# Attention over a graph: the probabilities turned in 32x32 blocks on VectorE, and mixed by 32-row tiles on TensorE

### Which function is being tuned?

```python
q = (x @ Wq + bq).reshape(bs, n, 8, 64)      # k and v likewise
logits = einsum('bqhd,bkhd->bhqk', q, k) / sqrt(64)
logits = where(adj[:, None] > 0, logits, -1e9)
attn = softmax(logits, axis=-1)
out = einsum('bhqk,bkhd->bqhd', attn, v).reshape(bs, n, 512) @ Wo + bo
result = layernorm(x + relu(out))            # no scale or shift
```

### What was edited?

The probabilities are no longer turned by TensorE. VectorE turns each 32x32 block of a 128x1024 block in place of its position (one instruction per head), so that the four groups of 32 partitions hold keys of different blocks; TensorE mixes with 32-row tiles, four groups of rows times two heads, each group of rows into its own PSUM bank, four query tiles at a time, and ScalarE's copy puts the columns back in order. v is stored in blocks to suit. In a step VectorE takes the maximum of one head of the next step and turns that head of this one, then the other head. A batch is gone through in two halves of four query tiles; the mixing of a unit (one pair, four tiles) is cut into three chunks, in three of four slots. The ring of probabilities has two buffers instead of four. The inverse of the sums, the low part of the split and the residual move to GpSimd, the bias to a product with ones, the clipping to ScalarE.

```diff
+BLK = 32
+KB = P // BLK
+FJ = N // BLK
...
-                    sp.dma_start(v_all[one(b), tile * P:(tile + 1) * P, :].rearrange("o p n -> p (o n)"),
-                                 out_v[:, tile % V_RING, :]).then_inc(v_out[tile % V_RING], 16)
+                    for a in range(KB):
+                        sp.dma_start(v_all[one(b), :, :, KB * tile + a, :].rearrange("o g c d -> c (o g) d"),
+                                     out_v[a * BLK:(a + 1) * BLK, tile % V_RING, :].rearrange("c (g d) -> c g d", g=PAIRS)
+                                     ).then_inc(v_out[tile % V_RING], 16)
...
+    HALVES = 2
+    T = 4
+    UNITS = HALVES * PAIRS
+    STEPS = UNITS * T
+    CHUNKS = ((0, 11), (11, 22), (22, FJ))
+    NC = len(CHUNKS)
+    AHEAD = 2
+    RING = 2
...
     def out_slot(o):
-        return o // QT * STEPS + 30 + 11 * (o % QT) // 7
+        return o // T * (STEPS // HALVES) + 23 + T * (o % T)
...
+        v_block = sb("v_block", [P, FJ, P], F32)
+        prob_t = sb("prob_t", [P, 2, 2, FJ, T, BLK], F32)
...
+        score = [ctx.enter_context(nc.psum_tensor(f"score{n}", [P, N], F32)) for n in range(2)]
+        mixed = ctx.enter_context(nc.psum_tensor("mixed", [P, KB, HALF], F32))
+        outp = mixed[:, 0, :]
...
@@ gpsimd @@
             def normalise(r, t, head):
                 if head == 0:
+                    until(pool, exped, r, TILES, 2 * (t + 1))
+                    nc.gpsimd.tensor_tensor(row_inv[:, t % RING, :], row_sum[:, t % RING, :], neg_one[:, :], ALU.pow
+                                            ).then_inc(inverted, 1)
                     until(pool, inverted, r, STEPS, t + 1)
...
+                nc.gpsimd.tensor_scalar(part, part, inv, 1.0, ALU.mult, ALU.mult).then_inc(normed, 1)
...
@@ tensor @@
-            def turn(r, t, head):
...
+            def mix(r, u, c):
+                until(pe, v_in[c], r, UNITS * KB * 16, (u + 1) * KB * 16)
+                if c == 0:
+                    until(pe, turned, r, TILES, (u + 1) * 2 * T)
+                    until(pe, att_kept, r, UNITS, u)
+                for j in range(*CHUNKS[c]):
+                    for i in range(KB):
+                        rows = slice(i * BLK, (i + 1) * BLK)
+                        for head in range(2):
+                            cols = slice(head * HD, (head + 1) * HD)
+                            last = nc.tensor.matmul(mixed[cols, i, 0:T * BLK], v_block[rows, j, cols],
+                                                    prob_t[rows, u % 2, head, j, :, :].rearrange("p t r -> p (t r)"),
+                                                    start=j == 0, stop=j == FJ - 1)
+                last.then_inc(part_mixed, 1)
...
             def slot(r, t):
                 if there(r, t + AHEAD, STEPS):
                     scores(r, t + AHEAD)
+                u, c = t // T - 1, t % T
+                if c < NC and there(r, u, UNITS):
...
+                    mix(r, u, c)
                 for o in outs_of(r, t):
                     project_out(r, o)
...
@@ scalar @@
             def slot(r, t):
+                if there(r, t + 1, STEPS):
+                    exponential(r, t + 1, 0)
+                u = t // T - 1
+                if t % T == NC and there(r, u, UNITS):
+                    keep_att(r, u)
+                for o in outs_of(r, t, 1):
+                    clip(r, o)
+                if there(r, t + 1, STEPS):
+                    exponential(r, t + 1, 1)
+                for o in outs_of(r, t, -1):
+                    split_high(r, o)
...
@@ vector @@
-                until(dve, transposed, r, 2 * TILES, 2 * (2 * (t - RING) + head + 1))
+                until(dve, turned, r, TILES, 2 * (t - RING) + head + 1)
...
+            def turn(r, t, head):
+                until(dve, normed, r, TILES, 2 * t + head + 1)
+                u = t // T
+                if t % T == 0 and head == 0:
+                    until(dve, part_mixed, r, UNITS * NC, (u - 1) * NC)
+                nc.vector.transpose(prob_t[:, u % 2, head, :, t % T, :],
+                                    prob[:, t % RING, head, :].rearrange("p (j c) -> p j c", j=FJ)
+                                    ).then_inc(turned, 1)
...
             def slot(r, t):
                 for head in range(2):
+                    if there(r, t + 1, STEPS):
+                        mask_and_max(r, t + 1, head)
                     if t >= 0 and there(r, t, STEPS):
-                        keep_high(r, t, head)
-                    if there(r, t + AHEAD, STEPS):
-                        mask_and_max(r, t + AHEAD, head)
+                        turn(r, t, head)
...
+                for o in outs_of(r, t, 3):
+                    moments(r, o)
```

More of the change, by code:

```diff
@@ L264, in empty @@
                 else:
-                    until(dve, v_out[tile % V_RING], r, 16 * ROUND * QT // V_RING,
-                          16 + 16 * ((par * QT + tile) // V_RING))
+                    until(dve, v_out[tile % V_RING], r, KB * 16 * ROUND * QT // V_RING,
+                          KB * 16 + KB * 16 * ((par * QT + tile) // V_RING))
                     until(dve, filled, r, ROUND * ITEMS, par * ITEMS + n + 1)
@@ L320, in masks_of @@
     def masks_of(r, t, shift=0):
-        return [n for n in range(QT) if mask_slot(n) + shift == t] if r is not LAST else []
+        return [n for n in range(QT + 1 if r is not LAST else QT // HALVES) if T * n + 1 + shift == t]
     def rounds(engine, slot):
@@ L333, in there, with q_tile @@
         return not (r is FIRST and n < 0) and not (r is LAST and n >= per)
+    def q_tile(t):
+        t %= STEPS
+        return t // (T * PAIRS) * T + t % T
     with ExitStack() as ctx:
@@ L368, in attend @@
         inv_std = sb("inv_std", [P, 1], F32)
[L370 to L373, removed]
+        wo_raw = att[:, 0, :, :]
+        bias_raw = att[:, 1, 0, :]
+        score = [ctx.enter_context(nc.psum_tensor(f"score{n}", [P, N], F32)) for n in range(2)]
+        mixed = ctx.enter_context(nc.psum_tensor("mixed", [P, KB, HALF], F32))
+        outp = mixed[:, 0, :]
         wo_in = sem("wo_in")
         bias_in = sem("bias_o_in")
+        consts = sem("consts")
         wo_hi_done = sem("wo_hi_done")
         wo_lo_done = sem("wo_lo_done")
-        ident_zero = sem("ident_zero")
-        ident_done = sem("ident_done")
         qk_in = [sem(f"qk_in{n}") for n in range(2)]
-        v_in = [sem(f"v_in{n}") for n in range(2)]
+        v_in = [sem(f"v_in{n}") for n in range(NC)]
         adj_in_done = [sem(f"adj_in_done{n}") for n in range(2)]
@@ L385, in attend @@
         edges_made = sem("edges_made")
+        first_made = sem("first_made")
         masks_made = sem("masks_made")
@@ L413, in _, with load_qk, load_v @@
         def _(sp):
-            def load_qk(r, g):
-                until(sp, scored, r, STEPS, (g - 1) * QT)
+            def load_qk(r, u):
+                b, half, g = r + u // UNITS, u % UNITS // PAIRS, u % PAIRS
+                until(sp, scored, r, STEPS, (u - 1) * T)
                 sp.nop(nofuse=True)
[L417 to L422, removed]
+                sp.dma_start(q_part[:, u % 2, :, :].bitcast(F32),
+                             qk_all[one(b), g, :, QH:QL + 1, half * T * P:(half + 1) * T * P]
+                             .rearrange("o p w n -> p (o w) n")).then_inc(qk_in[u % 2], 16)
+                sp.dma_start(k_part[:, u % 2, :, :].bitcast(F32),
+                             qk_all[one(b), g, :, KH:KL + 1, :].rearrange("o p w n -> p (o w) n")
+                             ).then_inc(qk_in[u % 2], 16)
+            def load_v(r, u, c):
+                b, g = r + u // UNITS, u % PAIRS
+                lo, hi = CHUNKS[c]
+                until(sp, part_mixed, r, UNITS * NC, (u - 1) * NC + c + 1)
                 sp.nop(nofuse=True)
[L424 to L427, removed]
+                for i in range(KB):
+                    sp.dma_start(v_block[i * BLK:(i + 1) * BLK, lo:hi, :],
+                                 v_all[one(b), g, :, lo:hi, :].rearrange("o c j d -> c (o j) d")
+                                 ).then_inc(v_in[c], 16)
             def load_adj(r, n):
-                until(sp, masks_made, r, QT, n - 1)
+                if r is FIRST and n < T + 2:
+                    if n > 1:
+                        sp.wait_ge(first_made, n - 1)
+                else:
+                    until(sp, masks_made, r, QT, n - 1 - T)
                 sp.nop(nofuse=True)
@@ L444, in _ @@
             load_qk(FIRST, 0)
-            for n in range(QT):
+            sp.dma_start(wo_raw, wo.rearrange("(g p) n -> p g n", p=P)).then_inc(wo_in, 16)
+            sp.dma_start(bias_raw, bo.rearrange("(a n) -> a n", a=1).to_broadcast([P, D])).then_inc(bias_in, 16)
+            for n in range(T):
                 load_adj(FIRST, n)
-                if n == 3:
-                    load_v(FIRST, 0)
+            for c in range(NC):
+                load_v(FIRST, 0, c)
             load_qk(FIRST, 1)
```

(130 more changed lines are left out.)

146 lines of the change are left out of this document (51 added, 95 removed).

### What did one profiled run look like?

The page is one execution under the profiler, slowest core; times in us unless marked ns, Lnnn a source line. Parts: engine busy times, 40 slices in busy tenths (PEclk is TensorE's granted clock), DMA queues, the critical chain, the costliest instruction groups (busy, mean ns, idle before and its releaser), DMA issues.

```text
span 4481.5 us, 83622 instructions
## 1 busy us (share of the span) xinstructions
PE 4326.9 (97%) x28672; PEld 3125.9 (70%) x28672; DVE 2659.7 (59%) x4780; ACT 2107.7 (47%) x3621; POOL 1618.1 (36%) x1783
## 2 busy tenths in 40 slices
PE   8999999998999999999999999999999999999998
PEld 6888888886666666666666666666666666666665
DVE  3333333332767676767666666767676767676765
ACT  2122122121655564646465555555564646465653
POOL 0000000000454544545454545454544545454543
PEclk9999999999999999999999999999999999999999
DMA  6455455454322322223222223222322223222221
GB/s 213 172 194 197 171 194 197 171 194 169 111 95 95 107 74 100 86 92 111 68 107 78 95 76 105 83 93 95 107 74 100 90 88 111 72 102 78 95 85 34
DMA packets 239890, 513.26 MB, mean 115 GB/s; under 512 B 16000, under 2 KB 81536, under 8 KB 231296
## 3 DMA queue, kind: packets, MB, share of 16 engines
q1 hardware_dynamic: 239488, 508.10, 32.4%
HBM read 306.71 MB, written 201.33 MB: 113 GB/s over the span
## 4 chain that ended last, share of the span: by engine, by line
PE 64%; DVE 9%; issue 2%; DVEq 0%; DMA 0%; ACT 0%; POOL 0%; POOLq 0%
PE mixed L571 22%; PE turned L556 20%; PE score L543 14%; PE outp L585 9%; DVE z L691 2%; DVE prob_t L677 2%; DVE stats L697 2%; DVE z L694 2%; DVE prob L664 0%; DVE mean_var L700 0%; DMA qk<-qk_all 0%; DVE row_inv L671 0%; DVEq L30 0%; DVE att_lo L682 0%; DVEq L699 0%
## 5 line engine op out<-in xcount | busy, mean ns | idle before, releaser
L497 POOL TENSOR_SCALAR prob<-prob,row_inv 128x1024 f32<-128x1024 f32 x1024 | 1142.4, 1128 | 1651.9 <-DVE row_inv L671 1651.9
L664 DVE CUSTOM_DVE_ANT_0 prob<-score,mask 128x1024 f32<-128x1024 f32 x1024 | 1247.5, 1219 | 404.4 <-PE score L543 403.8
L556 PE MATMUL turned<-ident,prob 128*128 128x128 f32 x8192 | 1147.2, 281 | 101.5 <-DVE prob_t L677 99.0
L556 PEld LDWEIGHTS turned<-ident,prob 128*128 128x128 f32 x8192 | 888.6, 141 | 484.7 <-issue 320.6
L623 ACT ACTIVATE prob_t<-turned 128x512 f32<-128x512 f32 x1024 | 613.0, 599 | 1229.6 <-PE turned L556 1228.0
L616 ACT ACTIVATE prob<-prob,neg_max 128x1024 f32<-128x1024 f32 x1024 | 1169.4, 1142 | 29.3 <-DVE neg_max L664 29.3
L571 PE MATMUL mixed<-prob_t,v_pair 128*64 128x256 f32 x8192 | 1018.4, 392 | 2.9 <-DVE att_lo L682 2.9
L543 PE MATMUL score<-qk 64*128 64x512 f32 x6144 | 851.4, 409 | 18.9 <-DMA qk<-qk_all 11.4
L677 DVE COPY prob_t<-turned 128x512 f32<-128x512 f32 x1024 | 704.6, 688 | 205.3 <-PE turned L556 203.1
L571 PEld LDWEIGHTS mixed<-prob_t,v_pair 128*64 128x64 f32 x8192 | 552.2, 139 | 322.5 <-issue 105.7
L543 PEld LDWEIGHTS score<-qk 64*128 64x128 f32 x6144 | 540.4, 185 | 197.5 <-issue 96.9
(11 more groups left out here) (40 smaller groups left out, 2834.7 us busy)
## 6 DMA issues: line engine op xcount, KB each, us to landing
qk_all<-out_qk SPq DMA_DIRECT2D x256, 512.0 KB, 2.8
qk<-qk_all SPq DMA_DIRECT2D x64, 2048.0 KB, 8.4
adj_in<-in_adj_dram SPq DMA_DIRECT2D x128, 512.0 KB, 3.5
x_raw<-in_x_t_dram SPq DMA_DIRECT2D x32, 1024.0 KB, 7.1
v_all<-out_v SPq DMA_DIRECT2D x128, 256.0 KB, 2.0
v_pair<-v_all SPq DMA_DIRECT2D x64, 512.0 KB, 4.5
x_res<-in_x_dram SPq DMA_DIRECT2D x128, 256.0 KB, 2.9
out_dram<-z SPq DMA_DIRECT2D x128, 256.0 KB, 2.9
```

The costliest lines, as they stand in the source:

```text
L497: nc.gpsimd.tensor_scalar(part, part, row_inv[:, t % RING, head:head + 1], 1.0, ALU.mult, ALU.mult).then_inc(normed, 1)
L556: last = nc.tensor.transpose(turned[half][:, n * P:(n + 1) * P], prob[:, t % RING, head, k * P:(k + 1) * P], ident[:, :])
L664: nc.vector.tensor_tensor_reduce(out=prob[:, t % RING, head, :], in0=score[head][:, :], in1=mask[:, q, :], scale=-SCALE, scalar=3e38, op0= ...
```

### How long did it take before?

| what | before |
|---|---|
| median of 3 runs | 4480.29 us |
| the profiled execution's own time, its span | 4483.26 us, 4481.5 us |
| busy share of TensorE matmul, its weight load | 97%, 70% |
| busy share of VectorE, ScalarE, GpSimd | 59%, 47%, 36% |
| granted TensorE clock, mean over the span | 0.989 |
| turns on TensorE (line 556), 8192 matmuls | 1147.2 us busy |
| mixing on TensorE (line 571), 8192 recorded matmuls | 1018.4 us busy |
| read-out of the row maximum on VectorE, of the row sum on ScalarE | 83 ns, 190 ns each |
| power of one column on GpSimd (line 510) | 569 ns each |
| chain that ended last, share of TensorE, of VectorE | 64%, 9% |

### Faster or slower?

Slower: a run takes 2.9% more time than it did.

The changed kernel takes 4611.29 us (median of 4 runs, 4588.70 to 4623.24) against 4479.21 us for the kernel before (4 runs): ratio 1.0286, 95% interval 1.0272 to 1.0300. It is 132 us slower, where 4165 us had been forecast.

What follows compares the result with a forecast made beforehand. The prediction took a loop across VectorE, ScalarE and GpSimd, roughly 6.0 us a step, as the bound: 512 steps make 3070 us, with 1050 before and some 40 at the ends 4160; it predicted 4165 us, range 3840 to 5500.

Steps and rivals of the forecast that it cites:

- The turns come off TensorE, and 32-row tiles overlap: Attend stage: turns (1147 us busy) leave TensorE; eight tiles side by side give about 20 ns a pair, 3.5 us a chunk.
- The danger it named: Mixing on TensorE: 32-row tiles overlap no more than today's column tiles; chunk 11.8 us, kernel about 7000 us; slower overall 0.38.
- case of 40 ns a pair: Mixing on TensorE: at 40 ns per weight load and matmul, the kernel would take about 5000 us.
- A step is set by a loop of 6.0 us: Attend stage: maximum, exponential, inverse, normalising and turning take 5.5 us, with four hand-offs roughly 6.0 us a step.
- TensorE keeps up: Attend stage: three of four steps hold 1.65 us of scores and a 176-pair mixing chunk of 3.5 us, just enough.
- The ends: Outside the steps: projection stage before them ends near 1050 us, and some 40 us at the ends.

### Why was the prediction wrong?

The main cause of the slowdown: TensorE's instructions arrive too late while the loads are in flight. Cutting the mixing into 32-row products raised the recorded matmuls from 28,672 to 77,952, each with a weight load, and TensorE now stops in the middle of work, mostly once per about 764 instructions. These gaps were 437 us of a 3000 us stretch, 0.98 us of each 6.72 us step, and 206 of the 207 longer than 0.5 us ended 1.1 to 1.8 us after a packet of the instruction queue had landed. With half as many products of twice the width, the same columns and the same transfers, the gaps vanished but for 3.7 us in 2800 and the kernel took 4218.06 us instead of 4611.29: 393 us, against the 132 us by which the change is slower than the kernel before. That run, which is 5.8% faster than the kernel before, shows about what the change would have brought without the gaps.

- **The turns come off TensorE, and 32-row tiles overlap.** Right. The prediction gave eight tiles side by side 20 ns per weight load and matmul, 3.5 us a chunk; measured were 176 pairs in 2.96 us, 17 ns. The danger it named, that tiles would overlap no more than before and the kernel would take 7000 us, did not come about. It was the only reason given for a slower kernel. That the range up to 5500 us holds the measured time is therefore luck. (Worked out in the same way, its case of 40 ns a pair gives about 5200 us and not the 5000 stated.)
- **A step is set by a loop of 6.0 us.** The loop named was maximum of the second head, exponential, inverse on GpSimd, normalising, turning, and the next maximum of the second head. Right, a little long. It is to be seen in the changed kernel's timeline of VectorE, ScalarE and GpSimd, from one such maximum to the next, 2409.90 to 2415.66, 5.76 us:

```profile
2409.90 1.19 DVE L706 CUSTOM_DVE_ANT_0 prob<-score,mask 128x1024 f32<-128x1024 f32 x1
...
2411.14 1.15 ACT L638 ACTIVATE prob<-prob,neg_max 128x1024 f32<-128x1024 f32 x1 [0.32 <-DVE neg_max L706]
...
2412.46 0.70 POOL L519 TENSOR_TENSOR row_inv<-row_sum,neg_one 128x2 f32<-128x2 f32 x1 [0.50 <-ACT prob L638]
...
2413.34 2.23 POOL L525 TENSOR_SCALAR prob<-prob,row_inv 128x1024 f32<-128x1024 f32 x2 [0.18 <-POOL row_inv L519]
...
2414.49 1.25 DVE L716 STREAM_TRANSPOSE prob_t<-prob 128x1024 f32<-128x1024 f32 x1 [0.27 <-POOL prob L525]
...
2415.66 1.19 DVE L706 CUSTOM_DVE_ANT_0 prob<-score,mask 128x1024 f32<-128x1024 f32 x1
```

  The turning, estimated at 1.2 us, took 1.24; the inverse took 0.70 us instead of the 0.57 of the similar power in the kernel before.
- **TensorE keeps up.** This is the step that failed. It was judged by the time a pair takes once it is issued: 1.65 us of scores and 3.5 us of mixing fit into 6 us. That the pairs must first reach the engine was no term of the sum. From 1504 recorded matmuls a batch (24,064 behind the projection stage, over 16) the change goes to 4584. The gaps lasted 1.07 us in the median where next to no data moved and 2.53 us under full traffic, and up to 6.7 us. That no wait of the program is behind them is shown by their places (after 166 of a chunk's 176 matmuls, mostly every 381 or 382 matmuls) and by two runs: with the products of every second block of keys kept as instructions but moving one column, the gaps stayed and the kernel took 4740.21 us; with those products left out they were gone, under the same loads.
- **The loads were no term either.** v is loaded four times over, once per group of 32 partitions, and v and k twice a batch: the data queue went from 508 to 810 MB. That alone did not cost the 400 us, for with half the mixing instructions and all the transfers the kernel took 4218.06 us. Nor did the count of instructions alone: with the full count and only small loads it took 4212.56 us, with 0.36 us of gaps left in a step. Only both together cost them. A gap of about 1 us can lie in the 1.2 to 1.6 us for which TensorE waits for VectorE ahead of the scores; a longer one pushes the loop back: VectorE's maximum waited 1.35 us a step for the scores (603.1 us over 446.5 steps), and 0.58 us in the run with half the instructions (274.2 over 472). Behind some gaps the granted clock was lower as well (0.50, 1.2 GHz, in the scores behind a gap of 2.3 us, which took 2.90 us instead of 1.66). How the loss divides between the gaps and this clock, no run separates.
- **The ends.** 1050 us before and 40 at the ends were allowed for. With the gaps gone, the span was 4214.9 us and 512 steps of 5.93 us make 3036: 1179 us for the rest, 89 more than allowed. The loop of 6.0 us made up for 36 of them. The forecast of 4165 us is thus 1.3% below what the kernel took without the gaps; with a shorter loop and longer ends, part of that closeness is luck.

What is inferred and not seen: the records show when a packet of instructions lands, but not which engine it is for, nor when it was asked for. That the gaps are late instructions follows from their ends, a steady 1.4 us or so behind such a packet, from their even spacing in instructions, from their going with the count and not with the columns, and from their going with the traffic: a step's gaps were 0.98 us with all loads, 0.60 with small loads of v, 0.36 with all loads small.

### What carries over to other kernels?

When a change cuts work into smaller instructions, count the instructions per microsecond that an engine must be fed, not only the time each one takes, and look for idle time with "issue" as its reason in the middle of work that waits for nothing. Where the count can't come down, make each instruction wider or take traffic off the DMA: here half the mixing instructions or most of the loads' bytes, either alone, was worth about 400 us. And read the granted clock of every run that takes work away from TensorE: with half the products left out it was 0.72 and hid what the gaps cost; with half as many products of twice the width it was 0.97, and the answer showed.

### What did the runs show of the hardware?

- The instruction queue's packets: leaving out 65,536 instructions (182,750 to 117,214) saved 250 packets (598 to 348) of 16.4 KB, 262 instructions each; a gap came mostly once per about 764, nearly three packets, and ended 1.43 us (median of 207) after a packet had landed. The Trainium skill, page Runtime: NRT & Kernel Launch, section Instruction fetch mechanics, says that a sequencer streams its instructions in 16 KiB blocks of 256 by a DMA queue of its own; these counts agree to 2%. The same section of the Trainium skill also says that the cost at a block's boundary is mostly hidden; here it showed as a gap at about every third block, of 1.07 us in the median where next to no data moved and of 2.53 us under full traffic.
- 32x64 tiles, eight at a time, took a float32 weight load and matmul of 128 columns every 17 ns, where two 128x64 tiles in the kernel before took one of 256 columns every 122 ns.
- With half the mixing left out and no gaps, the mean granted clock of the stage was 0.72, between its two levels of 1.2 and 2.4 GHz, with TensorE waiting 710.7 us for VectorE in 2800; with half as many products of twice the width it was 0.97, with 694.1 us of the same wait.
